# AdaLN block: x quantised three tiles ahead in the FFN stage, with new orders on four engines

### Which function is being tuned?

```python
def fp4_quant_dequant(x):                       # blocks of 16 along the last dim
    xb = x.reshape(shape[:-1] + (shape[-1] // 16, 16))
    scale = jnp.maximum(jnp.max(jnp.abs(xb), axis=-1, keepdims=True) / 6.0, 1e-12)
    idx = jnp.searchsorted(_MID, jnp.abs(xb / scale))
    return (_GRID[idx] * jnp.sign(xb) * scale).reshape(shape)

# mixer: normalised rows, one product with W_qkva, a scan, a product with q
h = _layernorm(x) * (1 + ca) + sa
q, kv, a = split(rms(h) * gamma @ W_qkva.T)
x = x + ga * q * scan(sigmoid(a), kv)
# FFN: every matmul operand is quantised in blocks
h = _layernorm(x) * (1 + cb) + sb
g = silu(fp4(h) @ fp4(w_gate).T) * (fp4(h) @ fp4(w_up).T)
x = x + gb * (fp4(g) @ fp4(w_down).T)
```

### Which lines change?

In the FFN stage, tile i's lists now hold the quantisation of x tile i + 3 and the statistics and normalisation of x tile i + 4. The high and low halves of x tile i + 3 and of hidden tile i are written in the same tile i. VectorE finishes the rounding of x before `h_magic`, and ScalarE gives the steps of x before those of the hidden tile. Before the first FFN tile, x tiles 0, 1 and 2 are quantised and split, and tile 3 is normalised. SyncE's list is arranged to match, and loads run up to six tiles ahead. The static tiles at each batch's start and end are four instead of three, and the loops have one pass less. On TensorE only the argument names of `tile` change; that hunk is left out here.

```diff
--- before.py
+++ after.py
@@ -151,14 +151,14 @@
 
             for b in range(B):
                 after = b + 1 if b + 1 < B else None
-                for t in range(LEAD):
+                for t in range(4):
                     body(b * NT + t, t % 2, b, t == 0, False, b, b)
-                with eng.Fori(b * NT + LEAD, b * NT + NT - 3, 2) as i:
-                    body(i, 1, b, False, False, b, b)
-                    body(i + 1, 0, b, False, False, b, b)
-                body(b * NT + NT - 3, 1, b, False, False, b, after)
-                body(b * NT + NT - 2, 0, b, False, False, after, after)
-                body(b * NT + NT - 1, 1, b, False, True, after, after)
+                with eng.Fori(b * NT + 4, b * NT + NT - 4, 2) as i:
+                    body(i, 0, b, False, False, b, b)
+                    body(i + 1, 1, b, False, False, b, b)
+                body(b * NT + NT - 4, 0, b, False, False, b, after)
+                for t in range(NT - 3, NT):
+                    body(b * NT + t, t % 2, b, False, t == NT - 1, after, after)
 
 
 
@@ -377,12 +377,19 @@
                 for n in range(NMIX, NROW):
                     spread_row(sp, n, ffn_rows_loaded)
 
+                def load_normalised(i, p):
+
+                    sp.wait_ge(f_xhat_ready, i - 1)
+                    sp.dma_start(xn_in[p], x1_tile[i]).then_inc(x_in_loaded[p], 16)
+
                 def group(i, p, b, first, last, kind):
                     if b == B - 1 and last:
 
                         sp.wait_ge(ssq_ready, NJ * NGA)
                         for t in range(2):
                             sp.dma_start(xn_in[t], x1_tile[t]).then_inc(x_in_loaded[t], 16)
+                        for t in range(2):
+                            load_normalised(t + 2, t)
                     if kind:
 
                         wait(sp, w_lo_ready, i)
@@ -435,36 +442,34 @@
                     sp.wait_ge(x2_ready, i + 1)
                     sp.dma_start(out_tile[i], gated[p]).then_inc(out_stored[p], 16)
 
-                def tile(i, p):
+                def slot(i, p):
+
                     static = isinstance(i, int)
-                    if not (static and i in (0, NTA - 1)):
-                        turn_x(i + 1, 1 - p)
+                    if not (static and i < 0):
+                        turn_h(i, p)
                     if not (static and i + 3 >= NTA):
-                        sp.wait_ge(f_xhat_ready, i + 2)
-                        sp.dma_start(xn_in[1 - p], x1_tile[i + 3]).then_inc(x_in_loaded[1 - p], 16)
+                        turn_x(i + 3, 1 - p)
+                    if not (static and i + 6 >= NTA):
+                        load_normalised(i + 6, p)
                     if not (static and i < 1):
-                        turn_h(i - 1, 1 - p)
-                    if not (static and i < 2):
-                        store(i - 2, p)
-                    load_residual(i, p)
+                        store(i - 1, 1 - p)
+                    if not (static and i + 1 >= NTA):
+                        load_residual(i + 1, 1 - p)
 
                 groups(sp, group)
-                sp.wait_ge(f_xhat_ready, 1)
-                sp.dma_start(xn_in[0], x1_tile[2]).then_inc(x_in_loaded[0], 16)
                 turn_x(0, 0)
+                load_normalised(4, 0)
                 turn_x(1, 1)
                 sp.wait_ge(x1_ready, NJ * NGA)
                 sp.dma_start(x1_group[NGA - 1], xr).then_inc(x1_stored, 16)
                 sp.wait_ge(x1_stored, 16 * NGA)
-                for t in range(LEAD):
-                    tile(t, t % 2)
-                with sp.Fori(LEAD, NTA - 5, 2) as i:
-                    tile(i, 1)
-                    tile(i + 1, 0)
-                for t in range(NTA - 5, NTA):
-                    tile(t, t % 2)
-                turn_h(NTA - 1, 1)
-                store(NTA - 2, 0)
+                for t in range(-1, 3):
+                    slot(t, t % 2)
+                with sp.Fori(3, NTA - 7, 2) as i:
+                    slot(i, 1)
+                    slot(i + 1, 0)
+                for t in range(NTA - 7, NTA):
+                    slot(t, t % 2)
                 store(NTA - 1, 1)
                 for p in range(2):
                     sp.wait_ge(out_stored[p], 8 * NTA)
@@ -602,19 +607,20 @@
                 for i in range(2):
                     ffn_shifts(i, i)
                     ffn_adaln(i, i, 0)
-                xq(0, 0, 0)
-                xq(1, 1, 0)
-                ffn_shifts(2, 0)
-                ffn_adaln(2, 0, 0)
-
-                def tile(i, p, b, first, last, b2, b3):
+                for i in range(2):
+                    xq(i, i, 0)
+                    ffn_shifts(i + 2, i)
+                    ffn_adaln(i + 2, i, 0)
+                xq(2, 0, 0)
+
+                def tile(i, p, b, first, last, b3, b4):
+                    if b4 is not None:
+                        ffn_shifts(i + 4, p)
                     h_scales(i, p)
                     if b3 is not None:
-                        ffn_shifts(i + 3, 1 - p)
-                    if b2 is not None:
-                        xq(i + 2, p, b2)
-                    if b3 is not None:
-                        ffn_adaln(i + 3, 1 - p, b3)
+                        xq(i + 3, 1 - p, b3)
+                    if b4 is not None:
+                        ffn_adaln(i + 4, p, b4)
                     if not (isinstance(i, int) and i < 1):
                         ffn_add_x(i - 1, 1 - p)
 
@@ -749,37 +755,40 @@
                         u_hi(i + 1, 1 - p)
                     else:
                         steps_of_x(0, 0)
+                        x_hi(0, 0)
                     weights(1)
                     decays(i, 2)
                     weights(2)
                     if not more:
-                        x_hi(0, 0)
+                        ffn_apply(2, 0)
                         steps_of_x(1, 1)
                     decays(i, 3)
+                    if not more:
+                        x_hi(1, 1)
+                        ffn_apply(3, 1)
                     weights(3)
 
                 act.wait_ge(ffn_rows_kept, 16 * (NROW - NMIX))
                 groups(act, group)
-                ffn_apply(2, 0)
+                steps_of_x(2, 0)
                 silu(0, 0, 0, 0)
-
-                def tile(i, p, b, first, last, b2, b3):
-                    if not (b == B - 1 and last):
-                        x_hi(i + 1, 1 - p)
-                    if not (b == 0 and first):
-                        h_hi(i - 1, 1 - p)
+                x_hi(2, 0)
+
+                def tile(i, p, b, first, last, b3, b4):
                     silu(i, p, b, 1)
                     silu(i, p, b, 2)
+                    if b3 is not None:
+                        steps_of_x(i + 3, 1 - p)
                     steps_of_h(i, p)
-                    if b2 is not None:
-                        steps_of_x(i + 2, p)
                     if not (b == B - 1 and last):
                         silu(i + 1, 1 - p, b + last, 0)
+                    if b4 is not None:
+                        ffn_apply(i + 4, p)
                     if b3 is not None:
-                        ffn_apply(i + 3, 1 - p)
+                        x_hi(i + 3, 1 - p)
+                    h_hi(i, p)
 
                 tiles(act, tile)
-                h_hi(NTA - 1, 1)
 
             @block.tensor
             def _(pe):
@@ -1269,6 +1278,7 @@
                     else:
                         quantise_x(0, 0)
                         first_stats(2)
+                        x_lo(0, 0)
                     weights(1)
                     if start:
                         weight_max(2, raw_down[0])
@@ -1278,24 +1288,24 @@
                         weight_scales()
                     weights(2)
                     if not more:
-                        x_lo(0, 0)
                         quantise_x(1, 1)
                     if two_more:
                         stats(i + 2, p)
                     mix(i, p, b, 3, first)
                     if two_more:
                         mean_var(i + 2, p)
+                    if not more:
+                        x_lo(1, 1)
+                        first_stats(3)
+                        quantise_x(2, 0)
                     weights(3)
 
                 groups(dve, group)
                 dve.wait_ge(wT_loaded, 16 * W_TURNS * (NGA - 1))
                 hidden(0, 0, 0, 0)
-
-                def tile(i, p, b, first, last, b2, b3):
-                    if not (b == B - 1 and last):
-                        x_lo(i + 1, 1 - p)
-                    if not (b == 0 and first):
-                        h_lo(i - 1, 1 - p)
+                x_lo(2, 0)
+
+                def tile(i, p, b, first, last, b3, b4):
                     if isinstance(i, int) and i == 0:
                         add_x(NGA - 1, (0, 1))
                     hidden(i, p, b, 1)
@@ -1304,35 +1314,36 @@
                     hidden(i, p, b, 2)
 
                     def x_step(step):
-                        if b2 is not None:
```

(16 more changed lines are left out.)

### Where does the old version spend its time?

One profiled execution on the slowest core, in us unless ns is written; L12 is line 12 of the kernel. 1 busy time (PEld: TensorE's weight loads), 2 busy tenths in 40 slices (PEclk: granted clock), 3 DMA queues, 4 the chain that ended last, 5 costly groups with the idle time before them and its releaser, 6 DMA issues.

```text
span 2048.4 us, 27228 instructions
## 1 busy us (share of the span) xinstructions
PE 1949.7 (95%) x9401; PEld 926.3 (45%) x9401; DVE 1612.1 (79%) x2080; ACT 619.2 (30%) x878; POOL 1058.9 (52%) x1083
## 2 busy tenths in 40 slices
PE   4889999999997999999999999999999999999996
PEld 2334444444443444444444444444444444444442
DVE  4768686868676888888888888888888888888884
ACT  2234343434322223223222232232232232222321
POOL 2255455555543556555555565565565555655641
PEclk7999999999999999999999999999999999999998
DMA  6845646554732433434334334334334333343342
GB/s 253 286 114 162 177 145 164 154 159 140 171 107 78 89 70 77 96 69 86 87 69 92 81 69 102 71 72 102 69 79 93 69 85 88 69 93 79 69 94 49
DMA packets 417862, 219.19 MB, mean 107 GB/s; under 512 B 356214, under 2 KB 356226, under 8 KB 417804
## 3 DMA queue, kind: packets, MB, share of 16 engines
q1 hardware_dynamic: 417804, 218.44, 42.7%
HBM read 96.48 MB, written 33.57 MB: 63 GB/s over the span
## 4 chain that ended last, share of the span: by engine, by line
PE 47%; issue 15%; DVE 14%; DMA 8%; POOL 7%; SPq 4%; ACT 2%; DVEq 0%; ACTq 0%; POOLq 0%
PE bank L883 22%; PE bank L830 14%; PE bank L904 11%; DMA arena<-arena 6%; DVE arena L1205 2%; SPq L355 2%; POOL arena L560 2%; SPq L412 2%; POOL arena L578 2%; DVE arena L1165 1%; DVE arena L1172 1%; DVE arena L1153 1%; DVE arena L1134 1%; PE bank L855 1%; ACT arena L698 1%
## 5 line engine op out<-in xcount | busy, mean ns | idle before, releaser
L883 PE MATMUL bank<-wgu_hi,arena 128*128 128x512 f16 (+1 forms) x3072 | 876.4, 362 | 22.6 <-DMA arena<-arena 22.3
L883 PE MATMUL bank<-wgu_lo,arena 128*128 128x512 f16 (+1 forms) x1536 | 556.0, 362 | 0.0
L830 PE MATMUL bank<-arena,wq_hi 128*128 128x512 f16 x1536 | 461.9, 383 | 16.1 <-DMA arena<-arena 9.3
L883 PEld LDWEIGHTS bank<-wgu_hi,arena 128*128 128x128 f16 x3072 | 300.9, 98 | 342.8 <-DVE arena L1172 21.7
L904 PE MATMUL bank<-wd_hi,arena 128*128 128x512 f16 x1408 | 430.9, 380 | 16.1 <-DMA arena<-arena 16.1
L830 PE MATMUL bank<-arena,wq_lo 128*128 128x512 f16 x768 | 293.6, 382 | 0.0
L904 PE MATMUL bank<-wd_lo,arena 128*128 128x512 f16 x704 | 267.6, 380 | 0.0
L586 POOL TENSOR_TENSOR arena<-arena,h_minus 128x1 f32<-128x1 f32 x64 | 97.8, 1529 | 320.5 <-DVE arena L1198 320.5
L830 PEld LDWEIGHTS bank<-arena,wq_hi 128*128 128x128 f16 x1536 | 150.8, 99 | 196.2 <-issue 16.1
L725 ACT ACTIVATE arena<-arena 128x1408 bf16<-128x1408 f32 x64 | 88.1, 1377 | 500.0 <-DVE arena L1205 500.0
L904 PEld LDWEIGHTS bank<-wd_hi,arena 128*128 128x128 f16 x1408 | 138.2, 98 | 185.0 <-DMA arena<-arena 18.3
(11 more groups left out here) (129 smaller groups left out, 2596.1 us busy)
## 6 DMA issues: line engine op xcount, KB each, us to landing
arena<-in_L_attn_x_dram SPq DMA_DIRECT2D x32, 1024.0 KB, 6.0
arena<-x_scratch SPq DMA_DIRECT2D x128, 256.0 KB, 2.7
x_scratch<-arena SPq DMA_DIRECT2D x16, 1024.0 KB, 4.3
out_dram<-arena SPq DMA_DIRECT2D x64, 256.0 KB, 2.2
arena<-in_L_wmod_dram SPq DMA_DIRECT2D x6, 1024.0 KB, 8.9
arena<-in_L_attn_W_qkva_dram SPq DMA_DIRECT2D x1, 3072.0 KB, 15.3
wgu_hi<-in_L_ffn_w_gate_dram SPq DMA_DIRECT2D x1, 2816.0 KB, 13.3
wgu_lo<-in_L_ffn_w_up_dram SPq DMA_DIRECT2D x1, 2816.0 KB, 10.6
```

What stands on the lines that cost most here:

```text
L830: last = pe.matmul(dst[m % 2][:, :].rearrange("p (j t) -> p j t", j=NJ), w[:, k, at], uT[p][:, half, :, k, :], start=(n == 0), stop=(n == ...
L883: last = pe.matmul(dst[n][:, 0:w], xT[p][:, half, k, :], wt[:, k, cut], start=(m == 0), stop=(m == 3 * KD - 1))
```

### How long did it take before?

| what | value |
| --- | --- |
| median of 3 runs | 2052.4 us (2047.46 to 2056.08) |
| the profiled execution | 2050.25 us, span 2048.4 us, mean granted clock 0.984 |
| TensorE matmul busy | 1949.7 us (95%) |
| VectorE busy | 1612.1 us (79%) |
| ScalarE busy | 619.2 us (30%) |
| GpSimd busy | 1058.9 us (52%) |
| chain that ended last | TensorE 47%, issue 15%, VectorE 14%, DMA 8%, GpSimd 7% |

### What was predicted before the run?

TensorE was taken to set the pace, busy 99.10 of 100 us. A net 0.8 us at the start and 0.9 us from loop passes made a gain of about 2 us: 2050.4 us, range 2044 to 2057.

### Did it help?

Change in run time: -1.1%.

The kernel after takes 2029.2 us (median of 4 runs, 2027.94 to 2032.95) against 2053.6 us for the kernel before (2047.46 to 2056.08; its median is of 4 runs here, one more than in the table ahead of the prediction). The ratio is 0.9887, with a 95% interval of 0.9864 to 0.9909: 1.1% faster.

A forecast was written before the change was run, and what follows sets the result against it.

The forecast's parts named there:

- the price of a loop pass: Middle of the FFN stage: TensorE's 10.9 us of waits in 25 pieces come with loop passes; one pass fewer per half gains 0.9 us.
- 0.44 us a piece: TensorE's wait per pass of the two-tile loop; two such pieces were to go, for 0.9 us.
- VectorE has 15.6 us to spare in every 100: Middle of the FFN stage: VectorE has this much spare time while TensorE, busy 99.10 of 100 us, sets the pace.
- its better spacing buys nothing: Middle of the FFN stage: the better spacing of VectorE's work was to gain nothing.
- the start: Start of the FFN stage: 7.2 us wait removed, less new waits of 4.4 and 2 us, net 0.8 us gained.
- the 7.2 us wait: Start of the FFN stage: TensorE's one-piece wait for x tile 2's late low half and transpose, which the change removes.
- 4.4 us for the last residual adds: Start of the FFN stage: adds move from 634.7 to near 642 us; TensorE, needing them about 638.6 us, waits 4.4 us.
- 2 us for the first down product: Start of the FFN stage: hidden tile 0 is quantised later, so this product waits about 2 us for its transpose.
- the tail: End of the kernel: its order was to stay as it is; no gain was put in for it.

### Why was the prediction wrong?

The main cause of the 24 us (2053.6 to 2029.2; 20.8 between the two traced executions, 20.7 of them between tiles 2 and 63) is that the transposed x no longer comes late to TensorE. Before, a chain closed over two tiles: matmuls of a tile, hidden product, VectorE's list down to the low half of the x tile two ahead, transpose, matmuls of that tile. It took 43.41 us, and the matmuls of two tiles need 42.76; 0.65 us was lost per pair of tiles. Two runs show it from both sides. With the chain made 0.29 us longer, by two tiny GpSimd operations, a pair took 0.29 us more and the kernel 9.0 us more (2061.7 against 2052.7). With it made 1.34 us shorter, by having ScalarE give the steps of x first and VectorE round x before `h_magic`, and nothing else, the gaps went and the kernel took 2028.5 us against 2050.6.

- **Wrong: "I take that as the price of a loop pass."** This is the step that failed. The waits of TensorE in the middle, 10.9 us in 25 pieces, came once per pass of the two-tile loop, and the prediction put them down to the loop and said that no order on other engines removes them. The row itself named a DMA inside SBUF, the transpose, as what ended the wait, and one piece stood where the code has no loop. The run with the shorter chain has the same 26 passes and no gap. Only 0.9 us was put into the sum for this; it measured 20.7 us between tiles 2 and 63.
- **Wrong in size too: 0.44 us a piece.** The idle time listed before the matmul (0.47 us) is less than what is lost. The matmuls of 384 columns ahead of it are listed as 0.33 us long but follow each other every 0.16 us, and that overlap of 0.17 us is lost too; the maxima on VectorE show 0.65 us per pair. Taking the idle sum as the most that could be won would still have given half of it. Busy time hid it as well: 99.1% before, 100% after, while the matmuls in 300 us went from 1455 to 1475 (1.4%). The Trainium skill, Perfetto Trace Analysis, Identifying the Most-Contended Engine, calls matmul busy time a poor measure of how close TensorE is to its limit and weight-load busy time a good one. The trace agrees: weight loads went from 141.48 to 144.11 us in 300.
- **Wrong: "VectorE has 15.6 us to spare in every 100", and its better spacing buys nothing.** Of its 3.4 us idle per tile, some 3.0 were waits for ScalarE inside its own list: 1.36 before the rounding of x, 1.41 and 0.17 before the low halves. Its list took 21.36 us from maximum to maximum, as long as TensorE's tile. The same waits explain why distance alone is not enough: with x three tiles ahead but the old orders, the kernel took 2038.7 us, 11.9 us less instead of 22. The chain through x then spans three tiles, but a second one over two tiles is left, through the low half of the hidden tile and its transpose to the down product. VectorE's waits lie on it too; it takes 42.91 us, and 4.9 us between tiles 2 and 63 were still lost in the traced execution, which was the fastest of the seven (2030.08 us).
- **Right in kind, and in size by luck: the start.** The prediction removed the 7.2 us wait and put in 4.4 us for the last residual adds and 2 us for the first down product, net 0.8 us. Measured were waits of 3.3 and 4.8 us, with the 7.2 us one gone and an earlier one of 3.0 us, which the prediction left out, gone too: net 2.1 us. Tile 2's maximum came 0.9 us sooner, but the traced execution of the kernel after was already 1.6 us late in the mixer stage, ahead of anything that was changed.
- **Right: the tail.** TensorE's last long wait was 13.3 us and is 13.2 us; the whole stretch behind tile 63 is 0.8 us longer.
- **Not foreseen: one part of the change is harmful alone.** Statistics first, in the kernel before, made it 20.5 us slower (2073.2 against 2052.7). GpSimd's 128x512 products then fall on VectorE's operations of 1408 columns. In the full change this overlap is there too (VectorE busy 278 of 300 us, 251 with the statistics late), but it is paid from slack: with late statistics the kernel took 2031.6 us and 21.38 us a tile, as the full change has. Whether the early statistics help the full change at all isn't shown.

So of the parts, the rounding order suffices alone, distance gives about half alone (by the medians), and early statistics alone cost 1%. In the change as made, distance and order remove the same gap, and their shares can't be added.

### What carries over to other kernels?

When a busy engine shows the same small gap once per period, take what the row names as its releaser at its word and add up the chain from that engine back to itself over the number of tiles that it spans; compare the sum with the work of as many tiles. A sum just above is a loss in every period, and moving one independent step out of it can win all of it. Idle time of another engine is spare only if that engine waits there for the one that sets the pace; idle time spent waiting for a third engine is part of its list.

### What did the runs show of the hardware?

When some operations of VectorE and GpSimd on SBUF overlapped, the later one was held up until the other had ended: VectorE's 128x1408 f32 product with two inputs in SBUF took 1.62 us alone and 2.57 us when it began (1498.69) inside a GpSimd product that ended at 1499.78. From that end to its own (1501.26) are 1.48 us, about its time alone. GpSimd's next product, begun at 1499.86, ended 1.14 us after VectorE's; at its shortest it takes 1.27 us. The Trainium skill, SBUF — State Buffer, SBUF: two separate sides, describes an exclusive lock held for the whole instruction between a GpSimd operation and a VectorE operation with two SBUF inputs; the trace agrees, with these numbers. Tiny operations are held as well: on the chain of the kernel before, GpSimd's 128x1 product at 1506.15 took 1.58 us, beside VectorE's two-input product that ran from 1506.06 to 1507.68, and the same operation took 0.19 us at its shortest. Such an operation, where nothing held it, cost 0.15 us on the path: two of them added 0.29 us.
